# A fused attention and mixture-of-depths block: the prologue ordered by need, and the first batch's late work spread out

## The chip, the cores and the metric

The kernel runs on one core of a Trainium2 chip. Its metric is the device time of one execution in microseconds; before the change it is 485.22 us, the median of three runs (483.4 to 485.34). The engines are TensorE (PE, with its weight loads PEld), VectorE (DVE), ScalarE (ACT), GpSimd (POOL) and SyncE (SP); SP and ACT also issue the DMA transfers here.

## The reference

The input x is 2 batches of 1024 tokens of 128 channels. The block has adaptive modulation in front of both halves:

```
mod = silu(c) @ wmod                     # six vectors: sa, ca, ga, sb, cb, gb
ga, gb = sign(.) * max(|.|, 0.25)
h = layernorm(x) * (1 + ca) + sa
x = x + ga * attention(h)
h = layernorm(x) * (1 + cb) + sb
x = x + gb * mixture_of_depths(h)
```

The attention has 16 heads of width 8. Queries, keys and values are each lifted to 32 latent columns; queries and keys are rotated (rope), queries pass through a further 32x32 map, the scores are causal, softmax, and the output is mapped back from the latents, then projected. The second half ranks the 1024 tokens of a batch by a router score; the 512 best get an MLP (128 to 512, gelu, 512 to 128) weighted by the sigmoid of their score, and all others pass through. Everything is float32.

## The kernel before

**Units.** Four heads of one batch are a unit; the 8 units (u = 0 to 7, batch 0 first) run one after another. A unit has two query halves, half 1 (tokens 512 to 1023) first, then half 0. Its keys come in blocks of 128, which gives 12 steps c = 0 to 11 (`CHUNKS`): 8 for half 1, 4 for half 0. A step computes the transposed scores of four heads in two pairs (`scores`, L1135, PSUM banks 0 to 3), ACT takes the exponential (`exps`, L490), POOL clears the upper triangle in the 8 diagonal steps (L671), and two steps later PE multiplies with the values (`values`, L1147, bank 6).

**Row maxima.** The softmax needs each row's maximum beforehand. So all scores of a unit are computed once more in the other orientation, in 38 pieces (`MAXES`, `max_scores` L1107; the diagonal ones add a mask, L1122), and DVE reduces each (`row_max`, L825). The first 27 belong to half 1. Then the negated maxima are transposed (`turn`, L1131), ACT copies them (L507) and issues a DMA of one row that puts them below the queries as two further rows (high and low part), against two rows of ones below the keys; so the score matmul subtracts the maximum. The operands have 96 rows (three parts that together give float32 accuracy), and the remaining 30 rows of the 128 were zero. `scores` read all 128. POOL wrote the zeros and ones of one of the two operand buffers (`stack`), and a DMA of 1 MB copied them to the other (L386).

**Preparation.** For each unit the q and k rows of four heads, split in a high and a low part (`q8`, stored to a scratch in HBM, 4 MB), are loaded as `s8` (`load_s8`, L329). PE lifts them in 8 projections (`project`, L1098; one for each of query or key, half, plain or rotated), ACT evicts them (`projected`, L466), POOL multiplies with cosine and sine and adds (`rotate`, L628, L630), PE applies the query map (`map_q`, L1104), and high and low parts go to `parts` (ACT L474, L482; DVE L817 or POOL L637). SP stores them to HBM in `stage` (L347) and loads them reordered into `stack` (`load_keys` L360, `load_first_queries` L367). The maxima of unit t+1 and the preparation of unit t+2 run between the scores of unit t. `q8` of the prologue occupies the buffer `stack[1]`, so unit 1's operands can land only when all of q8 has been stored. PE's small items share PSUM banks 4, 5 and 7 in turn (`work`, L239).

**The order.** `plan(t)` (L105) writes the order of unit t's 12 steps: it spreads the 38 maxima of unit t+1 over steps 1 to 11 by an estimate of ACT's work in each, and puts projections, query map and transposes (`JOBS`, L89) at fixed places. All engines walk through the same list. The prologue was two pieces: all four blocks of 512 tokens through layernorm and the qkv projection, then unit 0's preparation in the order `FIRST` (L245), rotated by DVE (`rotate_first`, L944) after an eviction by ACT; then a plan for t = −1 with all of unit 0's maxima, unit 1's preparation, the gates (17 dependent operations of a few columns in the change's form, fewer before; L778), the output map and three broadcasts (`rows`, L1050) between them. There the ring had four banks.

**SP's queue in the prologue.** s8 of unit 0 once blocks 0 and 1 are done, the store of batch 0's q8, the store of batch 1's q8, the stages of unit 0's half 1, s8 of unit 1, first queries and keys of half 1, the stages of half 0, their loads, the 1 MB copy, then unit 1.

**Late work.** `LATE` (L69) puts the second half of batch 0 into units 6 and 7, `TAIL` (L74) that of batch 1 behind the last scores: transpose of the attention output (yT), output projection and residual (x1), layernorm (z, whose square root needs another ACT table than the exponential), transpose (zT), router, comparisons that rank the tokens (`compare`, L868, DVE), MLP (f1, gelu, f2; L1207, L1216), the count of the comparisons (rank, L1224) and the final sum (fin, L940). POOL computed the residual in three steps (`residual`, L640).

## Time and profile before

| | |
|---|---|
| time of the profiled execution | 481.89 us |
| its span, first to last instruction | 480.0 us |
| median of the runs shown | 485.22 us |
| busy: PE, DVE, ACT, POOL | 400.8, 310.7, 267.0, 196.3 us |
| PE's weight loads | 232.4 us |
| mean granted clock of TensorE | 0.911 of full speed |
| moved by DMA | 67.80 MB, 141 GB/s |

The span begins with the first instruction; all positions are microseconds from there. Busy times of PE are those of overlapping, pipelined matmuls, so they are a guide and not a measure of its peak. The granted clock is 1.00 at 2.4 GHz and 0.50 at 1.2 GHz.

### The profile page before, as it was taken

The page shows a single profiled execution, that of the slowest core. Times are in us where ns is not written, and L with a number is a line of the kernel's source. Part 1 is how long each engine was busy: PE and PEld are TensorE (multiplying, and loading weights), DVE is VectorE, ACT ScalarE, POOL GpSimd, SP SyncE. Part 2 cuts the span into 40 slices and gives each one's busy share as a digit, 9 for nine tenths or more (in the row PEclk, how much of TensorE's full clock was granted, in tenths as well). Part 3 has the DMA queues.
Part 4 walks back from the last instruction along what each step waited for, and adds up shares of the span by engine and source line. Part 5 has one row for each costly group of instructions (what it writes and reads, how often), then busy time and mean ns, then how long its engine had stood idle before and what let it go on. Part 6 is the DMA issues. An engine that isn't in the chain of part 4 may idle for free.

```text
span 480.0 us, 7033 instructions
## 1 busy us (share of the span) xinstructions
PE 400.8 (84%) x2354; PEld 232.4 (48%) x2354; DVE 310.7 (65%) x671; ACT 267.0 (56%) x398; POOL 196.3 (41%) x184
## 2 busy tenths in 40 slices
PE   0884097759999999999999999999799798897595
PEld 0641064435555555455555555555454454375355
DVE  6786178926775875785787587578467841713766
ACT  2354025337657666666865766666654657823370
POOL 8000063435456377566745637556302110116600
PEclk9995555958999999999999999999999979999588
DMA  8159993693476379178547637914830000000011
GB/s 277 71 167 382 258 263 92 224 269 100 132 243 156 132 199 262 68 195 256 146 131 241 158 131 199 262 69 128 256 81 1 1 3 1 1 1 0 1 44 46
DMA packets 25890, 67.80 MB, mean 141 GB/s; under 512 B 2272, under 2 KB 7040, under 8 KB 22624
## 3 DMA queue, kind: packets, MB, share of 16 engines
q1 hardware_dynamic: 23376, 56.25, 39.0%
q10 hardware_dynamic: 2480, 11.11, 8.9%
q8 instruction: 20, 0.33, 0.3%
q14 instruction: 14, 0.11, 0.1%
HBM read 34.84 MB, written 30.41 MB: 136 GB/s over the span
## 4 chain that ended last, share of the span: by engine, by line
PE 54%; DMA 15%; DVE 13%; ACT 6%; issue 5%; POOL 3%; SPq 2%; ACTq 1%; DVEq 0%
PE ps L1118 14%; DMA stack<-operands 12%; PE ps L1157 10%; PE ps L1143 9%; DVE pm L825 4%; PE ps L1104 4%; ACT probs L490 3%; PE ps L1216 3%; PE ps L1207 3%; PE ps L1098 2%; PE ps L1122 2%; POOL parts L637 2%; DMA xs<-in_x 1%; PE ps L1195 1%; DMA s<-stack 1%
## 5 line engine op out<-in xcount | busy, mean ns | idle before, releaser
L825 DVE TENSOR_REDUCE pm<-ps 128x1 f32<-128x512 f32 (+3 forms) x304 | 192.1, 659 | 92.1 <-PE ps L1122 69.9
L490 ACT ACTIVATE probs<-ps 128x1024 f32<-128x1024 f32 (+1 forms) x192 | 152.0, 811 | 80.6 <-PE ps L1143 80.0
L1118 PE MATMUL ps<-stack 96*128 96x512 f32 (+3 forms) x384 | 140.4, 414 | 30.6 <-DMA stack<-operands 21.3
L1143 PE MATMUL ps<-stack 128*128 128x512 f32 (+3 forms) x384 | 116.6, 389 | 2.4 <-ACT probs L490 2.0
L1118 PEld LDWEIGHTS ps<-stack 96*128 96x128 f32 x384 | 72.1, 203 | 94.9 <-issue 77.3
L628 POOL TENSOR_TENSOR rope<-rope,tables 128x512 f32<-128x512 f32 x56 | 71.0, 1277 | 99.7 <-ACT rope L466 99.7
L671 POOL TENSOR_SCALAR_AFFINE_SELECT probs<-probs 128x512 f32<-128x512 f32 x64 | 40.6, 635 | 150.4 <-ACT probs L490 150.4
L1157 PE MATMUL ps<-probs,vu 128*32 128x512 f32 (+3 forms) x768 | 82.4, 502 | 5.0 <-ACT oc L521 5.0
L1143 PEld LDWEIGHTS ps<-stack 128*128 128x128 f32 x384 | 68.1, 197 | 17.9 <-issue 8.5
L466 ACT ACTIVATE rope<-ps,consts 128x512 f32<-128x512 f32 x64 | 43.3, 686 | 32.7 <-PE ps L1098 32.4
L1122 PE MATMUL ps<-maskb,identb 128*128 128x128 bf16 (+2 forms) x176 | 47.6, 270 | 0.0
L630 POOL TENSOR_TENSOR rope<-rope 128x512 f32<-128x512 f32 x28 | 35.7, 1275 | 2.2
L1098 PE MATMUL ps<-s,wsplit 96*128 96x512 f32 x64 | 32.7, 524 | 0.7 <-DMA s<-stack 0.7
L1122 PEld LDWEIGHTS ps<-maskb,identb 128*128 128x128 bf16 x176 | 18.1, 103 | 25.3 <-issue 19.5
L1157 PEld LDWEIGHTS ps<-probs,vu 128*32 128x32 f32 x768 | 15.5, 108 | 22.9 <-issue 10.5
L1104 PE MATMUL ps<-rope,weights 128*128 128x512 f32 x32 | 21.0, 744 | 5.5 <-DVE rope L953 5.5
L817 DVE SCALAR_TENSOR_TENSOR parts<-ps,bqk,parts 128x512 fp32r<-128x512 f32 x16 | 12.0, 750 | 14.6 <-ACT parts L474 14.6
L637 POOL TENSOR_TENSOR parts<-rope,parts 128x512 fp32r<-128x512 f32 x14 | 17.9, 1275 | 3.3 <-ACT parts L482 3.3
L1098 PEld LDWEIGHTS ps<-s,wsplit 96*128 96x128 f32 x64 | 14.4, 226 | 7.7 <-issue 6.8
L474 ACT ACTIVATE parts<-ps,bqk 128x512 fp32r<-128x512 f32 x16 | 11.0, 687 | 12.4 <-PE ps L1104 11.9
L860 DVE RECIPROCAL recd<-ps 128x16 f32<-128x16 f32 x16 | 4.0, 251 | 21.1 <-PE ps L1166 21.1
L1207 PE MATMUL ps<-late,weights 128*128 128x512 f32 x32 | 16.1, 649 | 0.4 <-ACT parts L556 0.4
(134 smaller groups left out, 371.9 us busy)
## 6 DMA issues: line engine op xcount, KB each, us to landing
operands<-parts SPq DMA_DIRECT2D x32, 512.0 KB, 2.8
stack<-operands SPq DMA_DIRECT2D x20, 768.0 KB, 9.2
stack<-operands ACTq DMA_DIRECT2D x12, 768.0 KB, 7.6
operands<-parts SPq DMA_DIRECT2D x32, 256.0 KB, 3.3
s<-q_scratch SPq DMA_DIRECT2D x21, 256.0 KB, 4.4
q_scratch<-stack SPq DMA_DIRECT2D x2, 2048.0 KB, 9.5
xs<-in_x SPq DMA_DIRECT2D x4, 256.0 KB, 7.1
tables<-in_tables SPq DMA_DIRECT2D x1, 1024.0 KB, 10.2
```

The source lines that it names most:

```text
L466: nc.scalar.activation(rope[:, rot, rope_at(u, a, half)], ps[:, prep_bank(u, "proj", n), :], ACT.Identity, bias=bias).then_inc(proj_ev, 1)
L490: nc.scalar.activation(probs[:, c % RING, 2 * pair:2 * pair + 2, 0:w], E[pair][:, :, 0:w], ACT.Exp).then_inc(exp_done, 1)
L628: nc.gpsimd.tensor_tensor(r, r, table[:, n:n + 512], ALU.mult).then_inc(rope_step, 1)
L630: nc.gpsimd.tensor_tensor(rope[:, 0, n:n + 512], rope[:, 0, n:n + 512], rope[:, 1, n:n + 512], ALU.add).then_inc(rope_done, 1)
L671: nc.gpsimd.affine_select(out=p, in_=p, compare_op=ALU.is_ge, fill=0.0, base=0, pattern=[[0, G], [1, 128]], channel_multiplier=-1).then_in ...
L825: nc.vector.tensor_reduce(pm[v % 2][:, i // 4, i % 4, j:j + heads, part], ps[:, work(t, "max", m), 0:heads * w].rearrange("p (j n) -> p j ...
L1098: mm(bank_free("proj", n, u, bank=prep_bank(u, "proj", n)), wsplit[:, 2 * a + rot, :], s8[:, a, 512 * half:512 * half + 512], start=True, ...
L1104: mm(bank_free("wqk", ph, u, bank=prep_bank(u, "wqk", ph)), wqk, rope[:, 0, rope_at(u, 0, half)], start=True, stop=True).then_inc(wqk_mm, 1)
L1118: ins = mm(bank[:, j, :], st[0:SR, 0, i // 4, j0 + j, 128 * (i % 4):128 * (i % 4) + 128], st[0:SR, 1, part, j0 + j, 0:w], start=True, stop ...
L1122: ins = mm(bank[:, :, w - 128:w], identb[:], maskb[:].rearrange("p (o n) -> p o n", o=1).to_broadcast([128, heads, 128]), start=False, sto ...
L1143: ins = mm(E[pair][:, n, 0:w], st[:, 1, k // 4, j, 128 * (k % 4):128 * (k % 4) + 128], st[:, 0, q, j, off:512], start=True, stop=True)
L1157: ins = mm(O[32 * j:32 * j + 32, off:512], vu[t % 2][:, k, j, :], probs[:, c % RING, j, 0:w], start=(k == 0), stop=(c in LAST), skip_group ...
```

## The change

**Prologue.** SP reads unit 0's s8 in two halves, each as soon as its block of 512 tokens is done, and stores q8 in four blocks; those of blocks 2 and 3 follow unit 0's last load. PE projects unit 0 behind blocks 0 to 2, block 3 comes after unit 0's projections. The banks of the prologue are laid out singly (`T_BANK`, `QK_BANK`, `V_BANK`, `BANK`). DVE rotates unit 0 straight from PSUM, with the bias in the same instruction, and half 0 goes to `ynat` instead of sharing `rope`. The gates move to POOL. Row 98 and above of the operands are not read any more: `scores` takes 98 rows, the zeros, the copy and its waits are gone, and POOL writes ones to both buffers. Unit 1's preparation, the broadcasts and the output map sit behind chosen maxima (`BEHIND`), in a ring of three banks. 31 of unit 0's 38 maxima are computed ahead of its first step, the others in steps 0 to 2, and unit 1's maxima in steps 3 to 11. ACT takes the exponential's table ahead of the maxima.

**Plan.** One plan for all 96 steps. The turn of a half comes in the step behind its last maximum, ahead of the values; that of half 0 falls in the next unit's step 0. The transpose of half 1's output (norm) moves to the end of step 11.

**Late work.** Batch 0's yT and x1 stand in steps 0 to 3 of unit 6, both layernorms at 6 and 8 with one square root for both. f1 and gelu alternate block by block. Rank 0 and the final sums of batch 0 move from the tail into unit 7. In the tail x is added on PE (a matmul with the identity into the bank of x1), statistics and normalisation read that bank, and the residual is a matmul with a diagonal of the gate into it; POOL has no part in it. A square root of one column loads the table early. fin writes over proc.

```diff
+LATE = {(NU - 2, 0): [("yT", 0)], (NU - 2, 1): [("x1", 0)], (NU - 2, 2): [("yT", 1)], (NU - 2, 3): [("x1", 1)],
+        (NU - 2, 6): [("z", 0)], (NU - 2, 8): [("z", 1)],
         (NU - 1, 0): [("zT", 0)], (NU - 1, 1): [("zT", 1), ("router", 0)], (NU - 1, 2): [("router", 1)],
+        (NU - 1, 3): [("compare", 0)],
+        (NU - 1, 4): [(kind, n) for n in range(2 * FT) for kind in ("f1", "gelu")],
+        (NU - 1, 6): [("f2", 0)], (NU - 1, 8): [("f2", 1)], (NU - 1, 9): [("weights", 0), ("rank", 0)],
+        (NU - 1, 10): [("fin", 0), ("fin", 1)]}
+TAIL = [("values", NC - 2), ("yT", 2), ("values", NC - 1), ("norm", 1), ("sqrt", 0), ("x1", 2), ("yT", 3),
+        ("z", 2), ("x1", 3), ("zT", 2), ("z", 3), ("router", 2), ("f1", 8), ("zT", 3), ("f1", 9), ("gelu", 8),
+        ("router", 3), ("f1", 10), ("compare", 1), ("gelu", 9), ("f1", 11), ("gelu", 10), ("res", 2), ("res", 3),
+        ("f1", 12), ("gelu", 11), ("f1", 13), ("gelu", 12), ("f1", 14), ("gelu", 13), ("f1", 15), ("gelu", 14),
+        ("f2", 2), ("gelu", 15), ("weights", 1), ("rank", 1), ("fin", 2), ("f2", 3), ("fin", 3)]
...
+NM_PRE = NM_END[0] + 4
+MAX_AT = {0: (0, 2), 1: (3, NC - 1), **{v: (NC * (v - 1) + 1, NC * v - 1) for v in range(2, NU)}}
...
+BEHIND = {4: [("rows", 0, 0)], 6: [("proj", 0, 1), ("proj", 1, 1)], 8: [("rows", 1, 0), ("proj", 2, 1)],
+          9: [("proj", 3, 1)], 10: [("rows", 2, 0)], 12: [("wo", 0, 0)], 16: [("wqk", 0, 1)], 17: [("proj", 4, 1)],
+          18: [("proj", 5, 1)], 22: [("wqk", 1, 1)], 23: [("proj", 6, 1)], 24: [("proj", 7, 1)],
+          NM_END[0] - 1: [("turn", 0, 0)]}
+PRE = [x for m in range(NM_PRE) for x in [("max", m, 0)] + BEHIND.get(m, [])]
+BANKS = (4, 5, 7)
...
+            for i in range(2):
+                load_first_s8(i)
+                store_q8(i)
             stage(0, 0, 1)
             stage(0, 1, 1)
-            sp.wait_ge(q8_out[0], 16)
-            sp.wait_ge(proj_mm, 8)
-            load_s8(1)
             load_first_queries(0, 1)
             load_keys(0, 1)
+            stage(0, 1, 0)
+            sp.wait_ge(q8_out[0], 32)
+            load_s8(1)
+            load_keys(0, 0)
             stage(0, 0, 0)
-            stage(0, 1, 0)
             load_first_queries(0, 0)
-            load_keys(0, 0)
...
-            sp.dma_start(stack[1][SR:128].bitcast(F32), stack[0][SR:128].bitcast(F32)).then_inc(tails_in, 16)
+            for i in range(2, QD):
+                store_q8(i)
+            sp.wait_ge(q8_out[1], 32)
...
+            q_high(0, 0)
+            k_high(0, 1)
+            k_high(0, 0)
+            q_high(0, 1)
+            qk_high(3, 0)
+            qk_high(3, 1)
+            diagonals()
+            nc.scalar.activation(yb[:, 2:3], epsc[:], ACT.Exp)
...
+                dve.wait_ge(proj_mm, proj_count(0, i))
+                nc.vector.scalar_tensor_tensor(out=rope_tile(0, a, half, rot), in0=ps[:, BANK["proj", i, 0], :],
+                                               scalar=cols[:, QB + 2 * a + rot:QB + 2 * a + rot + 1],
+                                               in1=table[:, 512 * half:512 * half + 512], op0=ALU.add,
+                                               op1=ALU.mult).then_inc(first_ev, 1)
...
             rotate_first(0, 1)
             rotate_first(1, 1)
+            q_low(0, 0)
             k_low_first(1)
+            rotate_first(1, 0)
             rotate_first(0, 0)
+            k_low_first(0)
+            q_low(0, 1)
+            qk_low(3, 0)
+            qk_low(3, 1)
+            v_copy(3)
...
+            output_map()
+            output_constant()
+            load_values(0)
...
-                ins = mm(E[pair][:, n, 0:w], st[:, 1, k // 4, j, 128 * (k % 4):128 * (k % 4) + 128],
-                         st[:, 0, q, j, off:512], start=True, stop=True)
+                ins = mm(E[pair][:, n, 0:w], st[0:SR + 2, 1, k // 4, j, 128 * (k % 4):128 * (k % 4) + 128],
+                         st[0:SR + 2, 0, q, j, off:512], start=True, stop=True)
...
+                if k >= 2:
+                    for n in range(4):
+                        mm(bank[:, 128 * n:128 * n + 128], ident, xs[:, 4 * i + n, :], start=(n == 0), stop=False,
+                           skip_group_check=True)
...
+            for i in range(3):
+                transposes(i + 1)
+                project_block(i)
             pe.wait_ge(wsplit_done, 4)
+            for n in FIRST_PROJ[:4]:
+                project(0, n)
+            map_q(0, 0)
+            for n in FIRST_PROJ[4:]:
+                project(0, n)
+            project_block(3)
+            map_q(0, 1)
+            value_map()
```

## Rows read from the trace of the kernel before

**Rows 1.** Windows by stage: stretch, length, busy (instructions) by engine, PEclk, DMA share, GB/s.
```profile
core 0: us, PE busy (x) PEld busy (x) DVE busy (x) ACT busy (x) POOL busy (x), PEclk, DMA share, GB/s
60.00:98.40 38.40, 31.11 (x99) 19.13 (x98) 31.95 (x64) 13.76 (x29) 17.64 (x14) 0.68 0.71 201
98.40:143.80 45.40, 40.40 (x217) 23.63 (x217) 27.97 (x49) 27.94 (x39) 22.32 (x22) 0.86 0.62 179
143.80:183.80 40.00, 38.25 (x238) 21.31 (x237) 28.27 (x52) 27.07 (x40) 22.58 (x23) 1.00 0.62 179
...
344.00:392.20 48.20, 41.17 (x250) 23.58 (x250) 32.39 (x78) 26.76 (x36) 5.04 (x9) 0.93 0.17 41
...
436.00:480.00 44.00, 31.53 (x284) 21.44 (x282) 28.82 (x87) 14.68 (x24) 15.81 (x13) 0.80 0.08 25
```

**Rows 2.** Chain of waits in order of time: start, length, what.
```profile
28.74 5.07 DMA s<-stack
...
49.09 10.44 DMA stack<-operands
...
92.90 1.28 POOL parts L637
...
96.05 8.66 DMA stack<-operands
...
140.22 6.56 DMA stack<-operands
```

**Rows 3.** Timeline of SP's queue, prologue: start, length of issue, line, transfer.
```profile
29.53 4.98 SPq L344 DMA_DIRECT2D q_scratch<-stack  x2
...
46.54 1.88 SPq L336 DMA_DIRECT2D s<-q_scratch  x3
```

**Rows 4.** Windows of three stretches with the queues full.
```profile
36.00:42.00 6.00, 2.93 (x4) 1.17 (x4) 4.97 (x8) 3.29 (x6) 0.00 (x0) 0.50 1.02 415
...
50.00:58.00 8.00, 0.00 (x0) 0.00 (x0) 0.42 (x1) 0.00 (x0) 0.00 (x0) 0.50 0.97 232
70.00:74.00 4.00, 2.41 (x5) 0.77 (x3) 3.72 (x12) 0.69 (x1) 1.23 (x1) 0.50 0.97 178
```

**Rows 5.** Timeline of PE: start, length, line, tiles, count, idle before and its releaser.
```profile
59.73 1.08 PE L1118 MATMUL ps<-stack 96*128 96x128 f32 x4 [13.26 <-DMA stack<-operands]
...
73.64 0.77 PE L1118 MATMUL ps<-stack 96*128 96x512 f32 x1 [1.59 <-DVE pm L825]
...
90.24 0.28 PE L1131 MATMUL ps<-consts,nms 128*32 128x128 f32 x1 [1.16 <-DVE nms L840]
...
98.39 1.19 PE L1143 MATMUL ps<-stack 128*128 128x512 f32 x2 [0.39 <-ACT nmT L507]
...
104.75 1.12 PE L1118 MATMUL ps<-stack 96*128 96x128 f32 x4 [3.46 <-DMA stack<-operands]
...
146.83 0.66 PE L1118 MATMUL ps<-stack 96*128 96x128 f32 x4 [0.47 <-DMA stack<-operands]
```

**Rows 6.** Groups of a middle unit, 146.8 to 186.6: busy, mean ns, idle before.
```profile
L825 DVE TENSOR_REDUCE pm<-ps 128x1 f32<-128x512 f32 (+3 forms) x38 | 24.1, 659 | 9.9 <-PE ps L1122 7.0 <-PE ps L1118 2.1
L490 ACT ACTIVATE probs<-ps 128x1024 f32<-128x1024 f32 (+3 forms) x25 | 20.2, 818 | 8.3 <-PE ps L1143 8.3
L1118 PE MATMUL ps<-stack 96*128 96x512 f32 (+3 forms) x48 | 16.4, 385 | 0.9 <-DMA stack<-operands 0.5 <-DVE pm L825 0.4
L1143 PE MATMUL ps<-stack 128*128 128x512 f32 (+3 forms) x48 | 14.4, 382 | 0.0
...
L466 ACT ACTIVATE rope<-ps,consts 128x512 f32<-128x512 f32 x8 | 5.5, 686 | 1.7 <-PE ps L1098 1.7
```

**Rows 7.** Timeline of ACT and PE within unit 6.
```profile
380.22 1.28 ACT L490 ACT_TABLE_LOAD   x1
381.51 1.51 ACT L490 ACTIVATE probs<-ps 128x768 f32<-128x768 f32 x2
...
383.15 0.41 PE L1118 MATMUL ps<-stack 96*128 96x384 f32 x1 [2.24 <-DVE pm L825]
```

**Rows 8.** Timeline of the tail: PE's transposes of compare 1, DVE behind its comparisons.
```profile
461.43 0.65 PE L1200 MATMUL ps<-consts,late 1*128 1x1 f32 x8
...
472.24 1.34 DVE L931 TENSOR_TENSOR late<-ps,bc 128x512 f32<-128x512 f32 x2
```

More of the change, by code:

```diff
@@ L95 @@
+JOBS = {(NC * (u - 2) + c, p): (*work, u) for u in range(2, NU) for (c, p), work in PREP.items()}
 ROPE_STEP = {1: (0, 1), 2: (0, 0), 3: (1, 1), 5: (1, 0)}
@@ new lines, with plan, act_cost @@
+MAX_AT = {0: (0, 2), 1: (3, NC - 1), **{v: (NC * (v - 1) + 1, NC * v - 1) for v in range(2, NU)}}
+STEP_COST, COPY_COST, HIGH_COST, JOB_COST, LATE_COST, MAX_COST = 400, 600, 600, 650, 800, 90
+SQRT_COST = 2600
+COPY_STEP = [(LAST[ph] + LAG + 1) % NC for ph in range(2)]
+def plan():
+    def act_cost(g):
+        t, c = divmod(g, NC)
+        return (G * CHUNKS[c][4] + STEP_COST + COPY_COST * (c in COPY_STEP) + HIGH_COST * (c in KH_STEP and t + 2 < NU) +
+                JOB_COST * sum((g, p) in JOBS for p in range(2)) + sum(LATE_COST + SQRT_COST * (x == ("z", 0)) for x in LATE.get((t, c), ())))
+    maxes, turns = {}, {}
+    for v, (first, last) in MAX_AT.items():
+        items = list(range(NM_PRE if v == 0 else 0, NM))
+        cost = [max_width(i, part) * n + MAX_COST for _, i, part, _, n in MAXES]
+        act = [act_cost(g) for g in range(first, last + 1)]
+        at, total = 0, sum(cost[m] for m in items)
+        for g in range(first, last + 1):
+            while items and (g == last or at + cost[items[0]] / 2 < total * sum(act[:g - first + 1]) / sum(act)):
+                m = items.pop(0)
+                at += cost[m]
+                maxes.setdefault(g, []).append(("max", m, v))
+                if m + 1 in NM_END:
+                    turns.setdefault(g + 1, []).append(("turn", NM_END.index(m + 1), v))
+    steps = []
+    for g in range(NC * NU):
+        t, c = divmod(g, NC)
+        mine, order = list(maxes.get(g, ())), []
+        norm = [("norm", 1, t - 1)] if c == 3 and t else [("norm", 0, t)] if c == NC - 1 else []
+        for left, rest in ((4, [("scores", 0, t)]), (3, [JOBS.get((g, 0))] + [("scores", 1, t)]),
+                           (2, turns.get(g, []) + [("values", 0, t)]), (1, [JOBS.get((g, 1))] + norm)):
@@ L506, in turned @@
                     act.wait_ge(row_in[half], 16 * v)
[L507 removed]
+                nc.scalar.copy(nmT[half], ps[0:8 * G, BANK["turn", ph, v], 0:128]).then_inc(nmT_done, 1)
                 act.wait_ge(nmT_done, 2 * v + ph + 1)
[L509 to L510 removed]
+                if v == 1:
+                    for out_done in q8_out:
+                        act.wait_ge(out_done, 32)
                 if v >= 2:
@@ L734, in _ @@
             normalise_first(1)
+            for i in range(2, QD):
+                dve.wait_ge(x_in[i], 16)
+                norm_stats(i, stats)
             dve.wait_ge(mod_mm, 1)
@@ L951, in rotate_first @@
-                then(ins)
-                plain, rotated = (rope[:, rot, rope_at(0, a, half)] for rot in range(2))
-                nc.vector.tensor_tensor(plain, plain, rotated, ALU.add).then_inc(rope_done, 1)
+                    i = PROJ.index((a, half, rot))
+                    dve.wait_ge(proj_mm, proj_count(0, i))
[3 more added lines that the diff above has]
+                                                   op1=ALU.mult).then_inc(first_ev, 1)
@@ new lines, in _ @@
+            for kind, n, u in PRE:
+                if kind == "max":
+                    max_scores(u, n)
+                elif kind == "turn":
+                    turn(u, n)
+                elif kind == "wqk":
+                    map_q(u, n)
+                elif kind == "rows":
+                    rows(n)
+                elif kind == "wo":
+                    output_map()
+                else:
+                    project(u, n)
+            for bank in (0, 1, 2, 3):
+                content_read(bank)
```

715 lines of the change are left out of this document (358 added, 357 removed).

## The prediction, made before the kernel was run

> **What bounds the kernel now.** I first cut the span into stages [rows 1]. A unit in the middle takes 40.0 us with TensorE (PE) busy for 38.3 of them at the full clock; eight units follow each other, and nothing else is near its limit. So time is lost only where PE isn't fed: before the first unit (98.4 us, granted clock 0.68 in its last stage), in unit 0 (45.4 us), in unit 6 (48.2) and after the last values (44.0). The chain of waits says what ends the waits of the prologue [rows 2]: a landing of 10.44 us of unit 0's operands, one of 8.66 us for unit 1's, and ahead of the latter the low part of the keys on GpSimd. SP's queue shows the order [rows 3]: the two 2 MB stores of q8 from 29.53, later unit 1's s8 at 46.54 ahead of unit 0's operands. While stores and stages run, the transfers move 415 GB/s, while operands are read 232, each time with the queues full [rows 4]. PE's events that I count from are the first maximum at 59.73, the turn at 90.24, the first scores at 98.39, and unit 1's first maximum at 104.75 [rows 5].
>
> The sums below are in the time of the profiled execution: 480.0 us span, 481.89 us as timed. The median of the runs shown is 485.22, 3.3 above; I add that at the end.
>
> **Start of unit 0's maxima.** The s8 of the first half is now read block by block, with a store of 1 MB ahead of its second part. Block 1's low parts should still be done near 27 us, as now (the s8 transfer that ends the wait starts at 28.74 behind two others [rows 2]), since PE and VectorE (DVE) run the same matmuls and evictions up to there. Half the bytes, behind half a store, land at about 33.5 instead of 33.8 [rows 2]: nothing gained. The Trainium skill, "DMA: Bandwidth & Descriptors", section "Measured (HBM→SBUF, 128 partitions, SWDGE, issued from GpSimd)", speaks against this edit: 64 KB takes 0.95 us there and 1 MB 6.15, which leaves some 0.6 us fixed per transfer. By that estimate three more small transfers would cost up to 1.8 us, and the end time would be 1.8 us later.
>
> Rotating straight from the bank drops one eviction of 0.69 us [rows 6] from the path; queries and keys are written at about 40.2 and 40.8. The stages go out at once, and the operands follow them with nothing between: keys issued at 45.2 instead of 49.09. In the middle of the kernel such a load lands 6.56 us after its issue [rows 2], not 10.44, so 51.8. But DVE now does rope, block 3's low parts, the masks and the map's first step before them, all in one queue: two more rotations of 2.1 us from 40.8, then about 8 us of block 3 behind a cold PE. That gives 53. The bounds are 51.8 (the landing) and 59.7 (as now). I take 53: **6.7 us earlier**.
>
> **Maxima up to the turn.** This stretch is 30.5 us (59.73 to 90.24). Out of it go the gates that DVE computed among the maxima (PE stood 1.59 us for it at 73.64 [rows 5], and somewhat less once more) and the value map, together some 4.5 us by the gaps; the turn also comes one maximum sooner (0.66 [rows 6]). I round to 25 us. From below DVE bounds it, 27 maxima of 0.66 us plus two low parts of about the same, 19.2 us. From above it is 30.5: the mean granted clock here is 0.68 [rows 1], mostly the lower level of 1.2 GHz, and the work uses a ring of three banks where it had four, so that PE may wait for more evictions. The nearest case is today's own stretch, so I stay near it. Turn at 78, first scores about 4 us later (copy, issue, landing of one row), at 82. Today: 98.39.
>
> **Unit 1's operands set the next event.** PE needs them at step 3 now, at step 1 before. k_low of the last half ends at 94.18 [rows 2], 3.9 us after the turn, as ScalarE (ACT) takes k_high after the turn's copy; that order stays. By this it would be 82. GpSimd (POOL) gives another bound: the last projections (behind maxima 23 and 24, at 75.5) need an eviction that now stands behind k_high, a rotation of three steps and both k_low at the end, 5×1.28 in all [rows 2]; that ends at about 84. I take 84. From there today's way to the first maximum takes 10.6 us (94.18 to 104.75): **94.6**. Steps 0 to 2 of unit 0 with seven maxima fill 82 to 92.5, as each costs ACT two exponentials of 1.0 us (0.82 over all widths) and one or two evictions of 0.69 [rows 6]. So PE stands some 2 us instead of the 3.46 now [rows 5]. SP passes more on the way: the stores of blocks 2 and 3 and the wait for them stand ahead of every transfer of unit 1. At 232 to 415 GB/s they end near 73, before unit 1's parts are ready; without that cover every us is on the path.
>
> From unit 1's first maximum to its first scores it is 39.0 us now (104.75 to 143.8 [rows 1]). Steps 1 and 2 without maxima are already behind: step 0 of a middle unit is such a step, 143.8 to 146.36 [rows 5], 2.56 us, so two are 5.1. So 94.6 + 34 = 128.6 against 143.8: **15.2 us**. With the turn at 73 and k_low at 80 it is 19.2; with the turn at 83.5 and k_low at 87.5, 11.8.
>
> **Edits at nothing.** The removed copy of 1 MB and the shorter memset lie off the path; the copy only fills the queues, and its absence is in the landing above. Scores over 98 rows instead of 128 stream the same columns: 96-row and 128-row matmuls of 512 columns take 0.385 and 0.382 us in one unit [rows 6], so no gain; the bounds are ±0.5 us. Gates on POOL are 17 small dependent operations from about 18 us, needed at 52; if each cost as much as a rotation step, 22 us, they are still covered. The later turn of units 2 to 7 takes away a wait of 0.5 us of PE for the minima, but the next operands' landing ends the same unit 0.47 us late, and takes it over: 0, at best 0.5 per unit (2.5).
>
> **Unit 6.** It runs 8.2 us over a middle unit. ACT changes its table four times within 8 us (one change is shown), DVE waits for both deviations, and PE stands 2.24 us and then has the half clock [rows 7]. Now both deviations are computed together, two loads of 1.28 us are saved, and the transposes and x1 move to steps 0 to 3, where they also fill part of the 2.4 us wait for unit 7's keys. Against it, x1 on DVE, three maxima's worth of work, now stands among the densest maxima. Bounds 0 and 8; I take half, **4 us**. In the rows a load costs just 1.28: the exponential begins at 381.51, with the load at 380.22. The Trainium skill, "ScalarE: Activation LUTs", section "What ACT_TABLE_LOAD costs", counts a drain of 1380 ns besides, 2.66 us per switch. By that the two saved would be worth 5.3 instead of 2.6 us, and the time some 2.7 us lower; the trace doesn't show the drain.
>
> **Unit 7 and the tail.** Rank 0 (1.6 us of PE) moves into unit 7, off the tail where it stood ahead of the next transpose: zero between them. In the tail the table for the square root is loaded under the last copies, x is added on PE instead of DVE, and compare 1, at 461.43 after four cold first-layer blocks [rows 8], now comes after three. Counting matmul by matmul it begins 5.3 us earlier at the half clock, 8.4 at the full one. DVE then needs 10 us of comparisons (up to 472.24), PE 5 first-layer blocks, the residual on PE and one second layer: together 15.2 cold. Then rank, and only then the last second layer of 3.6 us, exposed. The end is 6.5 us earlier warm and 1 later cold. I take **4**, as PE is fuller than before; bounds −1 and 6.5.
>
> **Sum.** 15.2 + 4 + 4 = 23.2; 481.9 − 23.2 = 458.7; plus 3.3 is **462 us**.
>
> **Rivals.**
> A. The maxima take the 30.5 us of today (half clock, three banks), and the tail stays cold. For it: the clock of 0.68 [rows 1], and DVE's first maxima waiting on PE. Against: the removed waits. 11.8 + 4 + 0.5 = 16.3, so 469.
> B. Late work only moves its stalls: unit 6 gains nothing, the tail 2. For it: DVE is busy 32.4 of 48.2 us there; against: the four table loads. 17.2, so 468.
> C. Unit 1's operands land as now, at 104.75, from whichever cause ahead of them: only the 5 us of steps 1 and 2 plus 8 remain, so 472.
> D. Everything warm: 19.2 + 6 + 6, so 454.
> E. Slower: SP's one queue. From 40.2 us up to unit 1's keys 14.3 MB pass it in order, and the wait for the stores holds unit 1's stages. At the slowest rate with the queues full, 178 GB/s [rows 4], that takes 80.3 us: first maximum at 121.5, first scores at 155.5 instead of 143.8, less 8: 489. It decides once those keys land after about 118. Against: 8.1 MB of these are stores and stages, at 415 GB/s, and 6.2 MB loads, at 232; that is 46 us, done by 87.
>
> **Chances.** Forecast 0.52 (own range 456 to 467), A 0.14, B 0.12, C 0.07, D 0.11, E 0.04. About 0.5% (2.4 us) is what a measurement of this kernel can tell from no change. Only E is near it: slower 0.03, same 0.02, faster 0.95. The range 453 to 473 holds A to D and leaves out E and the outer parts of C and D.
>
> **What would show it.** Right: unit 0's first maximum near 53, turn near 78, scores near 82, unit 1's first maximum near 94.6 and its scores near 128.6, middle units of 40.0, unit 6 near 44, two table loads there, compare 1 some 5 to 8 us nearer to the last values. Wrong: keys landing late behind the stores, POOL's last k_low later than 88, a stretch of maxima of 30 us, or units in the middle off 40.

## The result: faster by 4.2%, 2.4 us above the forecast

The changed kernel takes **464.35 us** (median of 4 executions, 461.83 to 467.33), the kernel before 485.14 beside it (4 executions, 483.4 to 485.34). The ratio is 0.9581, with a 95% interval of 0.9516 to 0.9647. Predicted were 462 us, between 453 and 473. The profiled execution of the changed kernel is the slowest of its four (span 465.4 us); that of the kernel before (481.9 us, span 480.0) lies below its four. So the two spans differ by 14.6 us where the medians differ by 20.8. In a second set of runs, on another chip, the changed kernel took 463.3 to 466.3 us (ratio 0.9645); its profiled execution, called "again" below, has a span of 463.5. Some executions of either kernel fell into a slower state with a lower granted clock; the times given leave them out, and where the profiled execution was one (e4, e5, e7, e9, e12, e13) only its single stages and rows are read.

Windows by stage of the kernel after, cut at the same events as [rows 1] (columns as there; the last two are unit 7 up to the end of its last values, and what follows them):

```profile
52.40:85.00 32.60, 25.21 (x80) 14.16 (x80) 21.75 (x38) 12.21 (x22) 19.13 (x15) 0.81 0.86 265
85.00:130.40 45.40, 44.62 (x231) 25.00 (x230) 31.56 (x56) 27.39 (x39) 24.74 (x23) 0.85 0.74 209
130.40:170.20 39.80, 38.44 (x240) 21.23 (x237) 28.77 (x53) 27.16 (x40) 22.65 (x22) 1.00 0.58 174
249.70:294.10 44.40, 42.78 (x240) 23.52 (x238) 28.63 (x52) 27.49 (x40) 22.72 (x23) 0.88 0.56 162
333.90:376.40 42.50, 38.15 (x252) 22.34 (x250) 32.00 (x78) 23.76 (x33) 5.15 (x9) 1.00 0.18 43
376.40:430.10 53.70, 47.72 (x340) 26.72 (x337) 17.13 (x51) 29.79 (x43) 12.54 (x15) 0.90 0.04 11
430.10:465.40 35.30, 26.56 (x224) 20.15 (x220) 20.16 (x72) 14.04 (x22) 0.00 (x0) 0.97 0.05 15
```

The same two last stages of the kernel before (the last row of [rows 1] begins 1.9 us ahead of the end of its last values; here both kernels are cut at that end):

```profile
392.20:437.90 45.70, 41.04 (x274) 22.97 (x270) 12.82 (x37) 29.42 (x42) 5.92 (x10) 1.00 0.01 2
437.90:480.00 42.10, 29.63 (x259) 20.64 (x256) 28.27 (x85) 14.09 (x21) 14.71 (x12) 0.79 0.09 26
```

PE's timeline of after at the events of [rows 5]:

```profile
52.41 1.09 PE L1190 MATMUL ps<-stack 96*128 96x128 f32 x4 [3.04 <-DMA stack<-operands]
...
70.45 0.47 PE L1190 MATMUL ps<-stack 96*128 96x512 f32 x1 [1.08 <-DVE parts L862]
...
79.40 0.40 PE L1203 MATMUL ps<-consts,nms 128*32 128x128 f32 x1 [1.62 <-DVE nms L885]
...
84.42 0.66 PE L1190 MATMUL ps<-stack 96*128 96x384 f32 x1 [1.60 <-DMA stack<-nmT]
...
84.97 1.20 PE L1215 MATMUL ps<-stack 98*128 98x512 f32 x2
...
99.20 0.56 PE L1190 MATMUL ps<-stack 96*128 96x128 f32 x4
```

Each stage, in profiled time (units 1 to 5 are 143.8 to 344.0 before, 130.4 to 333.9 after):

| stage | predicted | after | "again" |
|---|---|---|---|
| up to unit 1's first scores | −15.2 | −13.4 | −11.5 |
| units 1 to 5 | 0 | +3.3 | −1.1 |
| unit 6 | −4 | −5.7 | −5.0 |
| unit 7 up to its last values | 0 | +8.0 | +7.8 |
| behind the last values | −4 | −6.8 | −6.8 |
| sum | −23.2 | −14.6 | −16.6 |

The prologue and unit 6 hold most of the gain. What the tail gained, unit 7 gave back. Four questions were left: why unit 1 starts later than predicted, what in unit 6 was worth 5.7 us, where unit 7's 8 us come from, and why unit 4 took 44.4 us.

(Two details of what stands ahead of the prediction: the chain of gates had 11 operations on DVE before and has 17 on POOL after; and in the diff excerpt k_low_first(0) is not new, as it stood in the kernel before too.)

### The profile page after: what moved, and what is told of

The parts are those of the page before. It is cut to its first block, busy times and chain, and to the rows that moved or that the text cites. A ratio compares the mean times of both kernels' runs of the same rounds, so it can differ in the third digit from the quotient of the medians.

```text
span 465.4 us, 7156 instructions
## 1 busy us (share of the span) xinstructions
PE 405.4 (87%) x2386; PEld 234.4 (50%) x2386; DVE 300.5 (65%) x658; ACT 260.4 (56%) x389; POOL 190.8 (41%) x195
## 4 chain that ended last, share of the span: by engine, by line
PE 66%; DVE 9%; DMA 7%; ACT 7%; issue 6%; POOL 3%; ACTq 1%; SPq 1%; DVEq 0%; POOLq 0%
PE ps L1190 17%; PE ps L1229 15%; PE ps L1215 13%; PE ps L1176 4%; DMA stack<-operands 3%; PE ps L1194 3%; PE ps L1170 3%; PE ps L1305 3%; ACT probs L487 2%; DVE pm L870 2%; DMA operands<-parts 2%; DMA xs<-in_x 2%; POOL rope L651 2%; PE ps L1086 2%; ACT rope L464 1%
## 5 line engine op out<-in xcount | busy, mean ns | idle before, releaser
L1190 PE MATMUL ps<-stack 96*128 96x512 f32 (+3 forms) x384 | 137.9, 406 | 16.3 <-DMA stack<-operands 4.0
L1215 PE MATMUL ps<-stack 98*128 98x512 f32 (+3 forms) x384 | 117.3, 396 | 1.4 <-ACT probs L487 1.4
L1190 PEld LDWEIGHTS ps<-stack 96*128 96x128 f32 x384 | 71.0, 201 | 82.4 <-issue 76.0
L1229 PE MATMUL ps<-probs,vu 128*32 128x512 f32 (+3 forms) x768 | 85.0, 515 | 5.4 <-ACT oc L517 5.4
L1215 PEld LDWEIGHTS ps<-stack 98*128 98x128 f32 x384 | 68.4, 201 | 18.5 <-issue 9.6
L464 ACT ACTIVATE rope<-ps,consts 128x512 f32<-128x512 f32 x56 | 38.3, 685 | 21.4 <-PE ps L1170 16.3
L1194 PE MATMUL ps<-maskb,identb 128*128 128x128 bf16 (+2 forms) x176 | 47.8, 272 | 0.0
L1170 PE MATMUL ps<-s,wsplit 96*128 96x512 f32 x64 | 31.2, 508 | 4.2 <-issue 3.4
L1194 PEld LDWEIGHTS ps<-maskb,identb 128*128 128x128 bf16 x176 | 18.2, 104 | 26.3 <-issue 20.9
L1176 PE MATMUL ps<-rope,weights 128*128 128x512 f32 x30 | 19.2, 726 | 1.5 <-DVE rope L1006 1.3
L1305 PEld LDWEIGHTS ps<-w2g,parts 128*128 128x128 f32 x128 | 15.6, 202 | 2.4 <-issue 2.4
```

What stands on the lines that cost most here:

```text
L464: nc.scalar.activation(rope_tile(u, a, half, rot), ps[:, BANK["proj", n, u], :], ACT.Identity, bias=bias).then_inc(proj_ev, 1)
L1170: mm(bank_free("proj", n, u), wsplit[:, 2 * a + rot, :], s8[:, a, 512 * half:512 * half + 512], start=True, stop=True).then_inc(proj_mm, 1)
L1176: mm(bank_free("wqk", ph, u), wqk, rope_tile(u, 0, half, 0), start=True, stop=True).then_inc(wqk_mm, 1)
L1190: ins = mm(bank[:, j, :], st[0:SR, 0, i // 4, j0 + j, 128 * (i % 4):128 * (i % 4) + 128], st[0:SR, 1, part, j0 + j, 0:w], start=(j == 0), ...
L1194: ins = mm(bank[:, :, w - 128:w], identb[:], maskb[:].rearrange("p (o n) -> p o n", o=1).to_broadcast([128, heads, 128]), start=False, sto ...
L1215: ins = mm(E[pair][:, n, 0:w], st[0:SR + 2, 1, k // 4, j, 128 * (k % 4):128 * (k % 4) + 128], st[0:SR + 2, 0, q, j, off:512], start=True, ...
```

## Experiments

Eleven kernels, and the changed one once more, ran on three chips; times of one set share their runs of the kernel before, and ratios are to these. The unchanged "after" gave 0.9581 in one set and 0.9645 in another, so a difference of 0.6% between ratios of two sets tells nothing.

### e1 and e2: TensorE kept busy in its waits

```
+ def fill(bank, n):
+     for _ in range(n):
+         mm(bank, ident, w1, start=True, stop=True, ...)
  turn(0, 0):          + fill(bank, 2)   # ahead of the wait for the minima
  first scores:        + fill(ps[:, 0, :], 4)
  e2 also: first projection and first maximum, + fill(..., 4) each
```

> The changed kernel with TensorE kept busy in two waits of unit 0: two filler products (128x128 by 128x512, their result is overwritten unread) between the bank coming free for the first turn and the wait for the row maxima (idle 1.62 us at 79.40 in the changed kernel), and four more ahead of the wait for the bias rows that the first scores need (idle 1.60 us). Theory 1, unit 1's first maximum is late because TensorE ran at the lower clock from 78 to 98 us: the granted clock stays near 1.00 from 78 to 98, steps 0 to 2 of unit 0 are paced by ScalarE, unit 1's first maximum starts at 94 to 96 instead of 99.20, now behind a wait for its keys, its first scores at 126 to 127 instead of 130.38, and the whole time is 3 to 5 us below the changed kernel's 464.35. Theory 2, the keys' landing or ScalarE paces those steps whatever the clock: the first maximum stays within 1 us of 99.2 and the time within 1.5 us of 464.35. Theory 3, fillers only delay the turn: first scores at 86 or later and the time 1 us longer.

Measured: 461.2 to 465.5 us, ratio 0.9594 (0.9520 to 0.9668). PE in e1 (L1069 is the filler, L1194 a maximum):

```profile
77.19 3.49 PE L1069 MATMUL ps<-weights,consts 128*128 128x512 f32 x4
80.51 0.27 PE L1209 MATMUL ps<-consts,nms 128*32 128x128 f32 x1
...
86.35 0.70 PE L1221 MATMUL ps<-stack 98*128 98x512 f32 x2
...
96.93 0.66 PE L1194 MATMUL ps<-stack 96*128 96x128 f32 x4 [0.61 <-DMA stack<-operands]
```

Two products of scores take 0.70 us here and 1.20 in after. From the first scores to unit 1's first maximum it is 10.6 us against 14.2, and now PE waits for the keys. Unit 0 takes 42.5 us instead of 45.4. Theory 1 is right on the cause of those 3.6 us, not on the positions: the first scores come 1.4 us later (86.35, as theory 3 had it), the first maximum at 96.93 where 94 to 96 was expected, and unit 1's first scores at 128.88 instead of 126 to 127, 1.5 us ahead of after. In the time no gain can be told: the ratio lies between the two of the unchanged kernel. The profiled execution is the shortest of e1, so it can't show where the 1.5 us went in the others.

> The kernel with the fillers of the run above, and four more filler products ahead of each of two earlier waits: the wait for the first transposed halves at unit 0's first projection (idle 3.37 us before 32.62), and the wait for the first keys (idle 3.04 us before 52.41). If TensorE's lower clock sets the stretch of the first maxima (0.50 in 52.4 to 56, 0.68 in 56 to 58), the turn comes at 77.5 to 78.5 instead of 79.40 and the time is 1 to 2 us below the run above. If the landing of keys and VectorE's reductions set it, the turn stays at 79 to 80 and the time within 1 us of the run above. If fillers run into the arrival of their data, the first maximum starts after 53.

Measured: 467.0 to 468.8 us, ratio 0.9690. The first maximum starts at 54.18 without a wait, 2.1 us later than in e1, so the fillers ran past the keys' arrival; the turn comes at 83.38 instead of 80.51. The third outcome: here fillers ahead of data that was about to land delayed the work.

### e3: late work bunched

```
- (NU-2, 0): yT 0, (NU-2, 1): x1 0, (NU-2, 2): yT 1, (NU-2, 3): x1 1, (NU-2, 6): z 0, (NU-2, 8): z 1
+ (NU-2, 6): yT 0, (NU-2, 7): x1 0 yT 1, (NU-2, 8): x1 1, (NU-2, 9): z 0 z 1
```

> The changed kernel with batch 0's late work of unit 6 bunched again: its transposes, output products and normalisation in steps 6 to 9 as in the kernel before, not spread over steps 0 to 8; the one square-root table load stays, and the rest is as changed. Theory 1, the spreading is worth most of unit 6's gain: unit 6 takes 45 to 48 us instead of 42.5, and the time is 2.5 to 5 us above the changed kernel's 464.35. Theory 2, the gain comes from the second square root that went (its two table loads, 2.6 us) and from the planner's cost for the table load: unit 6 takes 42.5 to 43.5 us and the time is within 1.5 us of 464.35.

Measured: 466.7 to 472.9 us, ratio 0.9711 (0.9664 to 0.9757). Unit 6 by windows:

```profile
332.00:380.20 48.20, 42.09 (x252) 24.38 (x250) 31.70 (x78) 23.86 (x33) 6.23 (x10) 0.88 0.16 39
```

48.2 us, what the kernel before took [rows 1], although only one pair of table loads is left. Theory 1: without the spreading the gain of unit 6 is gone. What the two saved loads are worth is not shown by this. The clock is 0.88 here and 0.93 before; e3 has it at 0.50 from 368.6 on:

```profile
368.60:380.20 11.60, 10.64 (x50) 5.31 (x42) 7.34 (x21) 4.96 (x9) 2.39 (x4) 0.50 0.01 3
```

The kernel before had 6.8 us at 0.50 in its unit 6 (384.2 to 391.0). By an estimate from these two lengths, e3 lost up to half of the difference more than the kernel before, 2.4 us, and a gain of that size by the loads (2 × 1.28 us) would be hidden behind it.

### e4: ranks and last sums of batch 0 back in the tail

```
- (NU-1, 9): weights 0, rank 0; (NU-1, 10): fin 0, fin 1
+ (NU-1, 11): weights 0; TAIL: rank 0 behind x1 2, fin 0 and fin 1 behind zT 3
```

> The changed kernel with batch 0's router weights, ranks and last sums back at the places of the kernel before: the exponential in unit 7's step 11, the ranks behind the output product of the tail, the last sums behind the transposes of the tail. Theory 1, the ranks inside step 9 open the way to the lower clock at the end of unit 7 (0.50 to 0.58 in 422 to 428 in the changed kernel) and gain nothing in the tail, whose chain passes elsewhere: unit 7 and the tail together within 1.5 us of 89.0 or shorter, and the clock in the last steps of unit 7 near 1.00. Theory 2, they are off the tail's path thanks to the move: putting them back costs the 2.1 us of TensorE's small products and an exponential's table load of 1.28 us, so the time is 2 to 4 us above 464.35.

Measured: 461.2 to 463.1 us, ratio 0.9562 (0.9498 to 0.9627). The two last stages:

```profile
381.60:431.20 49.60, 43.51 (x276) 24.27 (x274) 13.61 (x40) 29.60 (x43) 12.41 (x15) 0.97 0.00 1
431.20:471.40 40.20, 31.56 (x285) 24.11 (x284) 22.68 (x83) 13.89 (x22) 0.00 (x0) 0.92 0.09 27
```

Unit 7 is 4.1 us shorter, the tail 4.9 longer, 89.8 together against 89.0. So moving the ranks is worth nothing on balance, as the time also says. Theory 1. With the ranks away PE waits 0.56 us for the copied outputs, as in the kernel before; in after it is 1.02 us (e11 below).

### e5: banks of their own between the maxima

```
+ BANK.update({x: n % 4 for n, x in enumerate([y for y in PRE if y[0] != "max"])})
```

> The changed kernel once more, beside the three runs below on one chip. Its time should be 461 to 468 us. In the runs so far the stretch from unit 0's first maximum to its turn took 27.0 us where the granted clock fell at 78 us and 29.5 to 31.0 us where it fell at 70 us, each time behind a wait of TensorE for the low part of unit 1's mapped queries. Theory 1, whether the clock falls there is decided by that wait: a profile has 27 us with a clock of 1.00 in 70 to 78, or 29.5 to 31 with 0.50, and nothing between. Theory 2, the stretch has a cause of its own (landing times, VectorE): its length does not go with the clock.

> The changed kernel with banks of their own for what is put between unit 0's first 31 maxima (unit 1's projections and query maps, the gate rows, the output map, the first turn): banks 0 to 3 in a ring of four, which are idle there, and the ring of three for maxima alone. It takes away the two waits of 1.08 and 1.09 us for the low part of unit 1's queries and the waits of 0.2 to 0.3 us for ScalarE. Theory 1, these waits both cost their own time and open the lower clock: the turn comes at 75 to 77 instead of 79.40, the clock stays near 1.00 up to the turn in each profile, first scores at 80.5 to 82.5, and the time is 3 to 5 us below the changed kernel run beside it. Theory 2, VectorE's reductions pace the stretch (19.3 us of work in 27): the waits move to the maxima's own banks, the turn comes at 78.5 or later and the time is within 1 us.

Measured: "again" 463.3 to 466.3 us, ratio 0.9645 (0.9601 to 0.9690); e5 464.0 to 468.4, ratio 0.9674. "Again" has a stretch of 28.4 us (52.14 to 80.51), with the clock at 0.78 in 70 to 80. Theory 1 said that there was nothing between 27 and 29.5 us, and is wrong there; still the lengths go with the clock. In e5 the waits for query parts are gone, and others stand in their place:

```profile
69.82 1.07 PE L1191 MATMUL ps<-stack 96*128 96x512 f32 x3 [1.59 <-DVE pm L871]
...
78.34 0.40 PE L1204 MATMUL ps<-consts,nms 128*32 128x128 f32 x1 [2.48 <-DVE nms L886]
...
84.32 0.66 PE L1191 MATMUL ps<-stack 96*128 96x384 f32 x1 [2.54 <-DMA stack<-nmT]
```

Theory 2: DVE's reductions take over. The turn comes 2.2 us sooner than in "again", the scores 1.1, the time not at all.

### e7 and e10: all maxima of unit 0 ahead of its scores

```
  e7:  - NM_PRE = NM_END[0] + 4     + NM_PRE = NM       (31 -> 38, and the second turn in PRE)
       - MAX_AT 1: (3, NC - 1)      + 1: (1, NC - 1)
  e10: NM_PRE = NM, but unit 1 from step 3, and on ScalarE
       + if n == 1: k_high(1, 0)    # ahead of the second turn
```

> The changed kernel with one part undone: all 38 maxima of unit 0 and both its turns ahead of its first scores, and unit 1's maxima from step 1 on, as in the kernel before (the change puts 31 and one turn ahead and the last 7 into steps 0 to 2). Theory 1, what is ahead of the first scores is paid in full and what lies in unit 0's steps is free beside ScalarE: 7 maxima of 0.69 us on VectorE and a second turn put the first scores 4 to 6 us later, at 89 to 91, and the time 3 to 6 us higher. Theory 2, the work is only moved, since TensorE is busy through unit 0's steps anyway (44.6 of 45.4 us): first scores 4 to 6 us later, but unit 0 is shorter by as much and the time is within 1.5 us.

Measured: 473.7 to 480.5 us, ratio 0.9913 (0.9869 to 0.9956), outside both theories: nearly the whole gain is gone. ACT's queue and PE in e7:

```profile
92.63 0.25 ACT L502 COPY nmT<-ps 32x128 f32<-32x128 f32 x1 [9.03 <-PE ps L1203]
...
93.65 0.62 ACT L479 CAST parts<-rope 128x512 fp32r<-128x512 f32 x1 [0.76 <-ACT nmT L502]
...
106.56 1.12 PE L1190 MATMUL ps<-stack 96*128 96x128 f32 x4 [11.04 <-DMA stack<-operands]
```

Unit 1's last key copy (L479) stands behind the second turn on ACT. Its keys land at 106.5, and PE, whose order is fixed, stands 11 us in step 1. Either the seven maxima themselves or this queue could be the cost.

> Again all 38 maxima and both turns ahead of unit 0's first scores, but with unit 1's last key copy on ScalarE ahead of the second turn, and unit 1's maxima from step 3 as in the changed kernel. In the run with all maxima first that copy stood behind the second turn (93.65 us), unit 1's keys landed at 106.5 and TensorE stood 11.04 us for them at step 1; its unit 1 began at 147.12. Theory 1, this queueing of the key copy is what made that run 15 us slower, and moving seven maxima is worth little: unit 1's first maximum has no wait over 1 us, its first scores come at 131 to 136, and the time is 465 to 470. Theory 2, the seven maxima and the turn ahead of the scores cost in themselves: first scores at 91 to 93 as in that run and unit 1's first scores at 137 or later, time 471 or more.

Measured: 463.5 to 467.3 us, ratio 0.9651 (0.9602 to 0.9700). The first scores come at 88.57, but unit 0 then takes 44.0 us and unit 1's first scores come at 132.59; in "again" they came at 132.34. Theory 1. Seven maxima more or less ahead of the scores are only moved. But e10 undoes two things of e7 at once, and no run separates them: the key copy's place, and the step in which PE wants the keys (3 instead of 1). The keys landed at 94.90 in e10 and at 106.51 in e7. An estimate from rows of both: e7's PE asked for them 2.9 us behind its first scores (at 95.5), e10's had 12.4 us of work up to its first maximum. With e7's late copy and e10's steps PE would have waited 1.5 us (92.62 + 12.4 = 105.0), with e10's copy and e7's steps 3.4 us (88.57 + 2.9 = 91.5). Either would have avoided most of the 11.

### e9: unit 0's input as a whole

```
  - for i in range(2): load_first_s8(i); store_q8(i)
  + wait for block 1; both load_first_s8; both store_q8
```

> The changed kernel with one part undone: unit 0's transposed input is loaded when both blocks of batch 0 are there, all six transfers in a row and the stores of the two blocks behind them; the change loads block 0's half and stores block 0 while block 1 is still being computed. Theory 1, the halves bring the first projection forward: it starts 1.5 to 3 us later than 32.62, the first maximum and first scores are later by as much, and the time is 1.5 to 3 us higher. Theory 2, the projections start with block 1's half, which is issued at the same moment either way but here behind three more transfers, and the first maximum waits for keys that are issued behind the stores: first projection 0.3 to 1 us later and the time within 1 us.

Measured: 461.7 and 466.8 us, ratio 0.9632 (0.9552 to 0.9713), a wide interval. First projection at 31.96 (32.62 in after, 32.39 to 32.86 in the other kernels), first maximum at 51.50 (52.41 in after, 51.35 to 54.18 in the others, so this difference tells nothing). Neither theory: the halves gain nothing. The store of block 0 ahead of the second half may cost those 0.6 us, which no run tests alone.

### e11, e12, e13: fillers at the end, split ranks, and all together

```
  e11 = e1, and in unit 7's last steps ahead of values' wait:  + fill(ps[:, 4, :], 2)
  e12 = e1, and rank 0's 64 products in parts of 24, 24, 16 behind steps 8, 9, 10
  e13 = e12 and e5's banks, three fillers ahead of the turn
```

> The changed kernel with the fillers of the first filler run (two ahead of unit 0's first turn, four ahead of its first scores) and two more fillers ahead of the wait for the copied outputs in unit 7's last steps (idle 1.02 us at 422.58 in the changed kernel). The ranks of batch 0, 64 products of one column, stay in step 9 just ahead of it. Theory 1, the idle wait opens the lower clock at the end of unit 7: the clock stays near 1.00 up to the last values, which come 49 to 50 us after unit 7's first scores instead of 53.3, and the time is 2 to 4 us below the first filler run's 461 to 465.5. Theory 2, the one-column products do (in the run that had them in the tail the last steps of unit 7 were at 1.00 and unit 7's first scores to its last values took 49.2 us): the clock falls all the same, the fillers run at the lower clock, and the time is the same or 1 us more.

> The changed kernel with the fillers of the first filler run, and the 64 one-column products of batch 0's ranks in three parts behind steps 8, 9 and 10 of unit 7 (24, 24 and 16 of them) instead of in one block behind step 9; weights and last sums follow one step later. Theory 1, one block of 1.6 us of one-column products opens the lower clock, parts of 0.6 us between wide products do not: clock near 1.00 to the last values, 49 to 50.5 us from unit 7's first scores to its last values, time 459 to 462. Theory 2, it is the wait of 1.02 us for ScalarE: clock falls at the same place, 53 us, time as the first filler run, 461 to 465.5.

Measured: e11 464.1 to 467.3 us, ratio 0.9637; e12 462.6 to 464.1, ratio 0.9593. First PE in after where the clock falls (0.58 in 422 to 425), then the last stages of e11, those of e1 (the same kernel without the two fillers at the end), and the same place in e12 with its clock behind it:

```profile
422.58 1.93 PE L1229 MATMUL ps<-probs,vu 128*32 128x512 f32 x8 [1.02 <-ACT oc L517]
```

```profile
378.80:428.80 50.00, 44.79 (x344) 25.36 (x342) 17.14 (x51) 29.76 (x43) 12.53 (x15) 1.00 0.04 12
428.80:465.30 36.50, 27.89 (x220) 21.03 (x220) 20.16 (x72) 13.94 (x22) 0.00 (x0) 0.95 0.05 15
```

```profile
373.10:424.00 50.90, 44.72 (x340) 25.24 (x338) 16.78 (x51) 29.82 (x43) 12.81 (x15) 0.97 0.04 12
424.00:459.30 35.30, 26.53 (x223) 20.14 (x220) 20.17 (x72) 14.01 (x22) 0.00 (x0) 1.00 0.05 15
```

```profile
434.51 1.53 PE L1236 MATMUL ps<-probs,vu 128*32 128x512 f32 x8 [0.88 <-ACT oc L518]
```

```profile
435.00:438.00 3.00, 3.00 (x32) 1.56 (x28) 0.17 (x1) 0.77 (x2) 0.57 (x1) 0.50 0.00 0
```

With the wait filled and the block of ranks in its place, the clock stays at 1.00 and unit 7 takes 50.0 us up to its last values instead of 53.7. With the ranks split and a wait of 0.88 us left, the clock falls all the same. So the one-column products alone don't bring the lower clock, and filling the wait keeps it away: e11's theory 1, e12's theory 2. The ranks have their part in the wait: without them (e4, and the kernel before) it is 0.56 us, and the clock didn't fall there.

The 3.7 us are not all the work of these fillers. In after the clock was at 0.50 twice in unit 7, from 422.5 to 429.3 and, 17 us earlier, from 405.4 to 408.8, behind a wait of 1.21 us for ScalarE:

```profile
404.00 0.50 PE L1215 MATMUL ps<-stack 98*128 98x256 f32 x2 [1.21 <-ACT probs L487]
405.40:408.90 3.50, 3.50 (x18) 2.13 (x11) 0.00 (x0) 0.44 (x1) 0.64 (x1) 0.51 0.00 0
```

That earlier stretch made the eighth step come 34.9 us behind unit 7's first scores instead of 33.3, which is 1.6 of the 3.7 us. In e11 and in e1, where nothing fills it either, the same wait was followed by no fall. Against e1, its own base, e11's fillers shorten unit 7 by 0.9 us, and unit 7 and tail together are no shorter (86.5 and 86.2 us). In the time e11 shows no gain either: in its tail the clock falls (0.50 in 438 to 441, 36.5 us instead of 35.3), and unit 5 took 46.5 us.

> The run with split ranks and, on top, banks of their own for what stands between unit 0's maxima, and three fillers instead of two ahead of the first turn (it idles 2.48 us there with those banks). If the clock is what the bank change lost (turn at 78.34 but steps 0 to 2 at 0.50): turn at 77 to 79, first scores at 83 to 85, unit 1's first scores at 126 to 128, and the time 1 to 3 us below the run with split ranks. If unit 1's keys or VectorE set the pace there: unit 1's first scores at 129 or later and the time within 1 us of it.

Measured: 464.0 to 468.9 us, ratio 0.9651. Turn at 79.22, first scores at 85.07, unit 1's at 127.62, with 0.77 us of wait for its keys: the earliest of all kernels, 2.8 us ahead of after, and no faster as a whole.

### The middle units

Units 1 to 5 took 39.7 to 40.1 us in most cases. PE in e11 at the start of a long one:

```profile
294.30 1.01 PE L1194 MATMUL ps<-stack 96*128 96x128 f32 x4 [1.94 <-DMA stack<-operands]
```

```profile
289.80:336.30 46.50, 44.03 (x238) 24.78 (x237) 28.71 (x52) 27.46 (x40) 22.70 (x23) 0.85 0.47 138
```

In e1, e2, e3, e10, e11, after and "again" this wait for the next unit's keys was there in 13 of 35 middle units. The four units over 40.2 us had waits of 0.96 (44.4 us, after's unit 4), 1.28 (41.6), 1.35 (41.7) and 1.94 us (46.5); nine others had 0.70 to 1.19 us and lost nothing. All four had a granted clock below 1.00. The wait came once in after, once or twice in e3, e10 and e11, not at all in "again", and three or four times in e1 and e2, both with a fast unit 0; but e11, with one as fast, had it twice. It differs between executions of one program; whether an earlier unit 1 brings it about is open.

## Why the prediction was right, and where not

**Start of the maxima**: 53 predicted, 52.41 measured, for another reason, so by luck. I let DVE's queue bind; PE waited for the keys, issued at 44.95 (45.2 predicted) and landed in 7.37 us (6.56 taken). Of the 7.3 us gained here, 4.1 are the earlier issue and 3.1 the shorter way to landing (10.44 before). Which edit brought them, SP's order or the rotation straight from PSUM, is read from the rows only; no run undoes either. The objection was an estimate of up to 1.8 us for three more small transfers (from the Trainium skill, "DMA: Bandwidth & Descriptors", section "Measured (HBM→SBUF, 128 partitions, SWDGE, issued from GpSimd)"): e9 does not separate them, as it keeps all six; the first projection at 32.62 shows no such delay against 33.94 before.

**Stretch to the turn**: 25 predicted, 27.0 measured (28.4 in "again"). The 25 took the removed waits at full value and none from the three-bank ring, which I had named only in the upper bound; it costs 1.08 and 1.09 us. Nor is the stretch a matter of PE's clock alone: it was 0.61 before (59.73 to 90.24) and 0.88 after (52.41 to 79.40), yet only 3.5 us went, with DVE busy for 19.3 of the 27.0.

**First scores**: 82 predicted, 84.97 measured: 1.4 from the turn, the rest from a row that lands 3.72 us after its issue. All 13.4 us of the stage lie ahead of this point (98.39 before); unit 0 itself took 45.4 us before and after.

**Unit 1's operands**: last k_low 84 predicted, 83.43 measured. **The step that failed is behind it**: 94.6 for the first maximum, counted by ACT's exponentials and the keys' landing. The keys did land at 95.04, but the maximum came at 99.20 and had no wait. PE ran steps 0 to 2 at the half clock (0.50 in 85 to 95), so that they took 14.2 us where 10.5 were predicted. The clock had fallen at 77.7, as the wait of 1.62 us for the minima began, and stayed low through it and the one of 1.60. e1 fills both: the clock is back at 1.00 from 80.3, the steps take 10.6 us, the first maximum comes at 96.93, and then the keys bind. From there to unit 1's first scores I took 34 us and it was 31.2. So the sum of the stage, 15.2, missed by 1.8 only because an error of 4.6 us met one of 2.8 the other way: luck.

**Edits at nothing**: right for the middle units' length (39.8; the 0.5 us for the minima went) and for the gates on POOL. The late stores went out at 62.87, and SP's wait for them held unit 1's first stage to 73.43, 3.1 us after its parts were ready (69.56 + 0.76): I had seen them end near 73 rightly, but taken the parts for later. The second stage at 75.90 went out with its parts (75.08 + 0.76), so nothing was left of the delay. Rival E did not happen.

**Unit 6**: 4 predicted, 5.7 measured. I had put it on two saved loads (2.6 us) and the spreading together. By e3 none of it is left without the spreading; the share of the loads stays open. A part of the 5.7 is the clock, 1.00 in after and 0.93 before. The load of 1.28 us is followed by its function at once, as before. The drain that the Trainium skill, "ScalarE: Activation LUTs", section "What ACT_TABLE_LOAD costs", counts besides each load stands in neither row:

```profile
362.18 1.28 ACT L549 ACT_TABLE_LOAD   x1
363.47 0.30 ACT L549 ACTIVATE std<-mv,epsc 128x8 f32<-128x8 f32 x1
```

**Unit 7 and the tail**: zero and −4 predicted, +8.0 and −6.8 measured, +1.2 together. The tail's mechanism was right: compare 1 stands 14.2 us behind the last values instead of 23.5, 9.3 us nearer where 5 to 8 were predicted, and the last second layer is exposed. I had counted 6.5 us for a warm tail and taken 4, as PE is fuller. It was warm: the clock was 0.97 after and 0.79 before. How much of the 6.8 us is the new order and how much the clock, no run separates.

```profile
444.28 0.62 PE L1291 MATMUL ps<-consts,late 1*128 1x1 f32 x8 [0.57 <-ACT late L559]
...
456.91 3.82 PE L1305 MATMUL ps<-w2g,parts 128*128 128x128 f32 x32
...
460.76 0.69 DVE L979 TENSOR_TENSOR late<-ps,bc 128x512 f32<-128x512 f32 x1 [2.28 <-PE ps L1305]
```

The failed term is the zero for unit 7. "Off the tail" is not free where PE is busy 47.7 of 53.7 us. With ranks and last sums back in the tail, unit 7 is 4.1 us shorter (e4): in these lie their 1.6 us of products and the half clock behind the longer wait. Of the other 3.9 us, 1.6 are the earlier stretch at the half clock (the kernel before had a wait as long there, 1.20 us, and no fall). The remaining 2.3 us no run separates; among them is the transpose of yT, which now stands ahead of the last values.

**Units 1 to 5**: 0 predicted, +3.3 in the profiled execution, all of it unit 4's half clock; −1.1 in "again".

**The total**: 23.2 us predicted and 20.8 between the medians, but 14.6 and 16.6 in the profiled executions, for which the sum was made: 458.7 us were predicted there, 467.33 and 465.42 measured. That the median came within 2.4 us of the forecast is in part luck. In the first set the kernel before ran at 483.4 to 485.3 us, above its profiled 481.9; beside "again" its median was 482.5, and the gain 17 us. Why the kernel before differs so between sets is open.

## What to carry to other kernels

Work moved off a tail is gained only where the engine that takes it has idle time; ask how far the last event of the stage that takes it moves. When an order is changed, look for the producer that then stands behind a longer wait in its own queue: a key copy behind a turn, together with keys wanted two steps sooner, cost 11 us of TensorE. In a kernel that TensorE paces, a wait of a microsecond can cost a second time, by the work that runs at the half clock around it; a range should hold both cases, and fillers are no sure way out. Compare a run with its own base, and not only with the first kernel: e11 against after showed 3.7 us, against e1 0.9.

## What was not expected of the hardware

An idle wait of 1.0 to 1.9 us of TensorE was in several places followed by the lower clock, at a cost of 1.8 to 6.7 us (e11's unit 5 the most). In unit 0 of after the clock fell as such a wait began and stayed at 0.50 for 20 us (78 to 98). Elsewhere waits as long, 1.39 us in unit 6 of "again" and 1.90 us at 385.26 in after, were followed by nothing, and the same wait of 1.21 us in unit 7 was followed by the lower clock in after and not in e1 or e11. With the waits of unit 0 filled, its steps ran at 1.00 in all five kernels that did it (e1, e2, e11, e12, e13), and so did the end of unit 7 in e11; the time of the whole kernel did not follow in any.
